# Region-masked attention: 32-row head slots, mask as extra contraction rows, heads in pairs

### What is the reference?

```python
B, T, C = x.shape                      # 8, 256, 128
H, R, K = 8, 16, 8                     # heads, region size, regions kept
qkv = x @ Wqkv + bqkv
q, k, v = ...                          # (B, H, Nr, R, Dh), Dh = 16, Nr = 16
q_avg, k_avg = q.mean(axis=3), k.mean(axis=3)
region_score = einsum('bhqd,bhkd->bhqk', q_avg, k_avg) * scale
_, topk_idx = top_k(region_score, K)
logits = einsum('bhnrd,bhnksd->bhnrks', q, k[..., topk_idx]) * scale
attn = softmax(logits.reshape(B, H, Nr, R, K * R))
out = einsum('bhnrk,bhnkd->bhnrd', attn, v[..., topk_idx])
return out.reshape(B, T, C) @ Wout + bout
```

### Which lines change?

Weights, bias and output weights go into zero-padded tiles that are cleared among the constants and loaded during the first attention. Region averages come from the region sums of x, projected. The region mask is written into rows 16 to 31 of each head's slot of q, against which k has a one-hot row per region, by a second bf16 matmul into the same PSUM tile. Scores contract 32 rows; heads go in pairs; probabilities are scaled by GpSimd before they are turned; v is the stationary operand and four heads write four groups of 32 rows of one tile. The bias of the output projection is added by GpSimd in `project2`.

```diff
+    (constants, VectorE)
+            nc.vector.memset(t.q2_w[:], 0.0).then_inc(t.padded, 1)      # also q2_b, q2_out
+            link(nc.vector.tensor_copy(t.identb[:], t.ident[:]))
+            link(nc.vector.tensor_reduce(t.same_batch[:], t.ident[:].rearrange("p (b r) -> p b r", b=B), X, ALU.add))
+            for i in range(4):
+                link(nc.vector.tensor_copy(t.region_hot[:, i, 16:32], hot[:]))
+    (first attention, SyncE: 16 small loads)
+    sp.wait_ge(t.padded, 3)
+    attention2_loads(nc, t, sp)
...
-def project2(nc, t, qkT, v, mask_tok, head, neg_head):
+def project2(nc, t, qT, kT, v):
...
+        chunks = [(1, g, c) for g in range(G) for c in range(4)] + [(0, g, c) for g in range(G) for c in range(4)]
         @block.gpsimd
-            nc.gpsimd.memset(w[:], 0.0).then_inc(zeroed, 1)
-            nc.gpsimd.memset(bias[:], 0.0).then_inc(zeroed, 1)
+            nc.gpsimd.memset(mask[:], 0.0).then_inc(zeroed, 1)
+            nc.gpsimd.memset(v[:].rearrange("p j h s -> p (j h s)"), 0.0).then_inc(zeroed, 1)
+            for g in range(4):
+                hb = t.h[:, 4 * g:4 * g + 4]
+                last = nc.gpsimd.tensor_tensor(hb, hb, rep(t.w["q2_ob"][:], 4), ALU.add)
...
         @block.tensor
+            def project(n):
+                a, g, c = chunks[n]
+                if n >= 4:
+                    pe.wait_ge(copied, n - 3)
+                nc.tensor.matmul(ps[n % 4][:], t.q2_w[:, a, g].rearrange("p i d -> p (i d)"), t.xT[:, 512 * c:512 * c + 512],
+                                 start=True, stop=False, skip_group_check=True)
+                regions = bcast(t.identb[:, 32 * c:32 * c + 32], RG)
+                extra = t.region_hot[:] if a == 1 else mask[:, g]
+                nc.tensor.matmul(ps[n % 4][:], extra.rearrange("p i s -> p (i s)"), regions,
+                                 start=False, stop=True, skip_group_check=True).then_inc(projected, 1)
+            # order: project 0-2; averages from xsum (4 matmuls); project 3-4; region scores (8, 32 rows);
+            #        project 5-7; v (16); wait masked; project 8-15
...
         @block.vector
-            for a in range(2):
-                dve.wait_ge(copied, 8 * a + 8)
-                for g in range(G):
-                    link(d.tensor_reduce(avg[:, a, g], qkT[:, a, g].rearrange("p (r k) -> p r k", k=RG), X, ALU.add))
-            for i in range(4):
-                ins = d.tensor_scalar(diag[:, :, i], ..., head[:, i:i + 1], None, ALU.mult)
-            for x in range(G * B):
-                link(d.max(top[:, x], rs[:, x]))
-                link(d.match_replace(rep8[:, x], top[:, x], rs[:, x], 3e38))
-            for x in range(4):
-                link(d.tensor_copy(mask_tok[:, 2 * x:2 * x + 2].rearrange("p a b k -> p (a b k)"), ps[4 + x][:]))
+            d.tensor_reduce(xsum[:], t.xT[:].rearrange("p (r k) -> p r k", k=RG), X, ALU.add).then_inc(summed, 1)
+            for i in range(4):
+                d.tensor_tensor(cross[:, i], ps[4 + i][:, 0:G * P]..., own, ALU.mult).then_inc(kept, 1)
+            d.tensor_reduce(rs[:], cross[:].rearrange("p i g b k -> p (i g) k b"), X, ALU.add).then_inc(kept, 1)
+            for x in range(8):
+                last = d.max(top[:, x], rs[:, x])
+            for x in range(8):
+                last = d.match_replace(rep8[:, x], top[:, x], rs[:, x], 3e38)
+            for i in range(4):
+                last = d.tensor_scalar(mask[:, :, i, 16:32], rep8[:, 2 * i:2 * i + 2], 2e38, NEG, ALU.is_lt, ALU.mult)
...
 attend2, @block.tensor
-                    last = nc.tensor.matmul(score[h % LEAD][:, j * S:j * S + S], qb[:, u, h // 4, h % 4, j * P:j * P + P],
-                                            kb[:, u, h // 4], start=True, stop=True)
+                    for e in range(2):
+                        if j == 0 and g >= 2:
+                            pe.wait_ge(exped, 2 * (g - 2) + e + 1)
+                        grp, i = slot_of(g, e)
+                        r = 32 * i
+                        mm = nc.tensor.matmul(score[g % 2][e][:, j * S:j * S + S], qT[r:r + 32, grp, b * S + j * P:b * S + j * P + P],
+                                              kT[r:r + 32, grp, b * S:b * S + S], start=True, stop=True)
...
-                for j in range(2):
-                    for tt in range(2):
-                        last = nc.tensor.matmul(mix[:, j * D + h * K:j * D + h * K + K], probT[:, h % 2, tt, j * P:j * P + P],
-                                                vb[:, u, tt, h * K:h * K + K], start=tt == 0, stop=tt == 1)
+                for tt in range(2):
+                    for i in range(4):
+                        g, e = 2 * m + i // 2, i % 2
+                        last = nc.tensor.matmul(mix[32 * i:32 * i + 32, half:half + S], v[:, 2 * b + tt, 4 * grp + i],
+                                                probT[:, g % 4, e, tt], start=tt == 0, stop=tt == 1)
+            # order for pair g: scores(g+2), turn_probs(g-1), mix_values of the four heads before, project_output per batch
 attend2, @block.vector
-                d.tensor_tensor(sm[:, h % 2]..., score[h % LEAD]..., region..., ALU.add).then_inc(masked, 1)
-                d.tensor_reduce(low[:, h % 2], sm[:, h % 2], X, ALU.min).then_inc(maxed, 1)
+                d.tensor_reduce(low[:, g % 3, e], score[g % 2][e][:].rearrange("p (j s) -> p j s", j=2), X, ALU.min).then_inc(maxed, 1)
+                d.reciprocal(inv[:, g % 3], rows[:, g % 3]).then_inc(inverted, 1)
+                d.tensor_copy(probT[:, g % 4, e].rearrange("p t s -> p (t s)"), turn[e][:]).then_inc(probT_ready, 1)
+            # order: row_max(g+1, 0), invert(g), row_max(g+1, 1), copy_turned(g-1, 0), copy_turned(g-1, 1)
 attend2, @block.gpsimd
+                pool.wait_ge(inverted, g + 1)
+                for e in range(2):
+                    p = prob[:, g % 3, e]
+                    nc.gpsimd.tensor_tensor(p, p, bcast(inv[:, g % 3, e], S), ALU.mult).then_inc(scaled, 1)
```

More of the change, by code:

```diff
@@ L1700, with attention2_loads @@
 NR = S // RG
-def project2(nc, t, qkT, v, mask_tok, head, neg_head):
+def attention2_loads(nc, t, sp):
+    wsrc = t.inp["L2_attn_Wqkv"].rearrange("c (a g i d) -> a c g i d", a=3, g=2, i=4)
+    bsrc = t.inp["L2_attn_bqkv"].rearrange("(a g i d) -> a i d g", a=3, g=2, i=4)
+    osrc = t.inp["L2_attn_Wout"].rearrange("(g i d) m -> i d g m", g=2, i=4)
+    n = 0
+    with nc.allow_non_contiguous_dma(reason="small weights, once"):
+        for a in range(2):
+            for g in range(2):
+                sp.dma_start(t.q2_w[:, a, g, :, 0:DH], wsrc[a, :, g]).then_inc(t.q2_in, 16)
+            for i in range(4):
+                sp.dma_start(t.q2_b[32 * i:32 * i + DH, a], bsrc[a, i]).then_inc(t.q2_in, 16)
+        for i in range(4):
+            sp.dma_start(t.q2_out[32 * i:32 * i + DH], osrc[i]).then_inc(t.q2_in, 16)
+    t.q2_count = 16 * 16
+def project2(nc, t, qT, kT, v):
     G = 2
@@ L1716, in project2 @@
+        avg = sb("avg", [P, 2, G, P])
+        cross = sb("cross", [P, 4, G, B, NR])
+        rs, top, rep8 = sb("rs", [P, 8, NR]), sb("top", [P, 8, TOP]), sb("rep8", [P, 8, NR])
+        mask = sb("mask", [P, G, 4, 32], BF16)
         ps = [ctx.enter_context(nc.psum_tensor(f"q2_ps{i}", [P, 512], F32)) for i in range(8)]
-        zeroed, w_in, projected, copied, v_copied, averaged, regions, masked, spread, chain_s = (
+        zeroed, summed, biased, projected, copied, averaged, avg_copied, crossed, kept, v_projected, v_copied, masked, topped, replaced = (
@@ L1722, in _ @@
+        HALF = 8
         @block.gpsimd
         def _(pool):
-            nc.gpsimd.memset(w[:], 0.0).then_inc(zeroed, 1)
-            nc.gpsimd.memset(bias[:], 0.0).then_inc(zeroed, 1)
[L1727 to L1732, removed]
-                for a in range(2):
-                    for g in range(G):
-                        sp.dma_start(w[:, a, g, :, 0:DH], wsrc[a, :, g]).then_inc(w_in, 16)
-                    for i in range(4):
-                        sp.dma_start(bias[32 * i:32 * i + DH, a], bsrc[a, i]).then_inc(w_in, 16)
+            nc.gpsimd.memset(mask[:], 0.0).then_inc(zeroed, 1)
[3 more added lines that the diff above has]
+                last = nc.gpsimd.tensor_tensor(hb, hb, rep(t.w["q2_ob"][:], 4), ALU.add)
+            last.then_inc(zeroed, 1)
+            pool.wait_ge(zeroed, 3)
@@ L1743, in _ @@
+            pe.wait_ge(t.q2_in, t.q2_count)
+            for n in range(3):
+                project(n)
+            pe.wait_ge(summed, 1)
             for a in range(2):
                 for g in range(G):
[L1745 to L1750, removed]
+                    last = nc.tensor.matmul(ps[4][:, P * (2 * a + g):P * (2 * a + g) + P], t.q2_w[:, a, g].rearrange("p i d -> p (i d)"),
+                                            xsum[:], start=True, stop=True)
@@ new lines, in _ @@
+            last.then_inc(averaged, 1)
+            for n in range(3, 5):
+                project(n)
+            pe.wait_ge(avg_copied, 1)
+            for g in range(G):
```

(199 more changed lines are left out.)

173 lines of the change are left out of this document (52 added, 121 removed).

### Where does the old version spend its time?

The page is one execution under the profiler, slowest core; times in us unless marked ns, Lnnn a source line. Parts: engine busy times, 40 slices in busy tenths (PEclk is TensorE's granted clock), DMA queues, the critical chain, the costliest instruction groups (busy, mean ns, idle before and its releaser), DMA issues. The chain is left out here.

```text
span 2198.2 us, 62694 instructions
## 1 busy us (share of the span) xinstructions
PE 1423.2 (65%) x23110; PEld 1179.4 (54%) x23110; DVE 1197.9 (54%) x3651; ACT 699.8 (32%) x2620; POOL 718.2 (33%) x1508
## 2 busy tenths in 40 slices
PE   0899315165515522699634997888888888888452
PEld 0566204121503311699614995677777777777332
DVE  1455763278225575477546665455555555555573
ACT  1555401132212410344342774322222222222431
POOL 4333222265130023455411222333333333333210
PEclk9999757599757755899856997655555555555565
DMA  5800016101710030599400000000000000000001
GB/s 106 310 1 1 1 26 184 39 0 41 236 29 1 0 153 25 166 323 322 166 3 1 1 1 1 1 0 0 0 0 0 0 0 0 0 0 0 1 0 39
DMA packets 116415, 119.58 MB, mean 54 GB/s; under 512 B 31197, under 2 KB 93218, under 8 KB 116274
## 3 DMA queue, kind: packets, MB, share of 16 engines
q1 hardware_dynamic: 88562, 98.64, 14.3%
q10 hardware_dynamic: 21120, 10.49, 1.6%
q0 software_dynamic: 6656, 9.55, 1.5%
HBM read 87.93 MB, written 34.87 MB: 56 GB/s over the span
## 5 line engine op out<-in xcount | busy, mean ns | idle before, releaser
L2264 POOL COPY r_states<-gs_h 128x16 f32 x256 | 54.3, 212 | 370.9 <-DVE gs_h L2240 370.9
L2255 POOL TENSOR_TENSOR gs_now<-gs_now 128x48 f32<-128x48 f32 x518 | 139.3, 269 | 41.1
L2172 PE MATMUL gs_r<-gs_h,r_wh 128*128 128x8 bf16 x2048 | 97.8, 174 | 84.1 <-DVE gs_h L2240 84.1
L2233 DVE TENSOR_TENSOR gs_rh<-gs_r,gs_h 128x16 f32<-128x16 f32 x256 | 68.6, 268 | 150.4 <-ACT gs_r L2200 150.4
L2240 DVE TENSOR_TENSOR_SCAN gs_h<-gs_weigh,gs_feed 128x48 f32<-128x48 f32 x256 | 66.0, 258 | 127.9 <-ACT gs_feed L2205 127.9
L2200 ACT ACTIVATE gs_r<-gs_r 128x16 f32<-128x16 f32 x256 | 47.1, 184 | 276.5 <-PE gs_r L2172 276.5
L2172 PEld LDWEIGHTS gs_r<-gs_h,r_wh 128*128 128x128 f16 x2048 | 74.8, 105 | 107.3 <-DVE gs_h L2240 107.3
L1501 POOL DMA_INDIRECT expert_rows<-e_yb,e_xb x96 | 95.4, 993 | 94.9 <-DVE e_yb L1636 92.6
L2172 PE MATMUL gs_c<-gs_rleft,r_wh 128*128 128x8 bf16 x3072 | 118.0, 168 | 0.0
L2172 PE MATMUL gs_r<-gs_hleft,r_wh 128*128 128x8 bf16 x3072 | 117.9, 168 | 0.0
L2172 PE MATMUL gs_z<-gs_hleft,r_wh 128*128 128x8 bf16 x3072 | 117.8, 168 | 0.0
(11 more groups left out here) (534 smaller groups left out, 3983.6 us busy)
## 6 DMA issues: line engine op xcount, KB each, us to landing
f_w<-in_experts_W_dram SPq DMA_DIRECT2D x96, 512.0 KB, 5.0
ex_xb<-sorted_in SPq DMA_DIRECT2D x40, 256.0 KB, 4.9
sorted_out<-ex_yb ACTq DMA_DIRECT2D x40, 256.0 KB, 5.1
tagged_in<-blank SPq DMA_DIRECT2D x12, 528.0 KB, 10.8
e_xb<-tagged_in SPq DMA_DIRECT2D x96, 66.0 KB, 4.5
sorted_in<-zeros SPq DMA_DIRECT2D x12, 512.0 KB, 8.4
f_rows<-expert_rows SPq DMA_DIRECT2D x8, 256.0 KB, 5.2
expert_rows<-e_yb,e_xb POOLq DMA_INDIRECT x96, 5.0
```

What stands on the lines that cost most here:

```text
L2172: last = nc.tensor.matmul(bank[g][i][:, m * B:m * B + B], t.wh_parts[wpart][:, g, k, m * P:m * P + P], parts[hpart][:, k * B:k * B + B], s ...
L2233: v.tensor_tensor(rh[:, i], r[:, i], now_h, ALU.mult).then_inc(rp_ready[0], 1)
L2255: g.tensor_tensor(now[k][:, slot].rearrange("p g w -> p (g w)"), full, full.bitcast(BF16)[:, 1:6 * W:2], ALU.subtract).then_inc(np_ready[k ...
L2264: g.tensor_copy(states[:, :, :, bass.ds(n, 1)].rearrange("p k b o -> p (k b o)"), h[:, (u + 1) % RH, :, 2]).then_inc(copied, 1)
```

### What were the times without the change?

| | |
|---|---|
| time, median of 3 runs | 2198.34 us (2198.21 to 2202.84) |
| the profiled execution's own time | 2199.99 us |
| its span | 2198.2 us |
| mean granted TensorE clock | 0.697 of full speed |
| busy share of the span: TensorE, VectorE, ScalarE, GpSimd | 65%, 54%, 32%, 33% |
| 1128 to 1154 us (q, k and v projections): span, TensorE busy, granted clock | 26.0, 16.74 us, 0.70 |
| 1154 to 1195 us (regions, mask): span, TensorE busy, VectorE busy, granted clock | 41.0, 12.13, 24.59 us, 0.58 |
| 1195 to 1341 us (heads): span, busy TensorE, VectorE, ScalarE, GpSimd, granted clock | 146.0, 145.61, 97.76, 106.65, 29.74 us, 0.99 |

### What was predicted before the run?

The prediction took a chain of waits to bound the first stretch, and TensorE, with VectorE as joint limit after the change, the second: 2198.3 - 30 - 32 + 2 = 2138 us, range 2115 to 2168.

### What happened to the run time?

Faster: a run takes 3.7% less time than it did.

The kernel with the change takes 2119.26 us (median of 4, 2117.11 to 2123.34) against 2200.59 us before (median of 4): ratio 0.9631, 95% interval 0.9617 to 0.9645, so about 81 us or 3.7% faster. The profiled execution took 2123.34 us, the slowest of its four, with a span of 2121.6 us, 76.6 us under that of before.

The account below looks back on a forecast made before the run.

Parts of the forecast that it names:

- The first stretch falls from 63 to 33 us: Clearing of the weight tile to first score: earlier loads, sums of x, no spread or copies; 30 us less.
- Second stretch 117 us: The 64 heads: 3.35 us per pair with waits, 107 for 32, plus 10 fill and drain; 117 instead of 149.
- TensorE and VectorE become joint limits: Per pair of heads in the second stretch: TensorE needs 3.0 us, VectorE 3.0 to 3.1, so both limit.
- Matmuls in different row or column groups overlap: Second stretch, as in the first attention: per pair 1.13 us of scores, and 0.55 of values with four 32-column groups.
- Without overlap 5.7 us a pair and 2214 us: Other side: 32-row and 32-column groups don't overlap; pair 5.7 us, second stretch 193, kernel about 2214; slower given 0.03.
- A granted clock that falls once TensorE has gaps: Milder miss: gaps of TensorE in each pair lower its clock, taking back some 10 to 25 us.
- the 2 us forecast for them: Start of the kernel: the new constants add about 2 us.

Follow-up runs that it names:

- run 8: Not a label of a run: the words say that 8 independent `max` operations on 128 x 16 elements take 0.71 us.

### Why was the prediction right, and where it missed?

The time came out at 2119.3 us, inside the forecast range of 2115 to 2168 and 19 us under the forecast 2138.

**Main cause.** TensorE had waited for 38 of the first 65 us and now waits for 2, and behind that each head takes 1.65 instead of 2.22 us, because TensorE's steps for it became shorter and the mask add left VectorE. Of 76.6 us between the two traces, 37.4 came from the first stretch (projections, ranking and mask, to the first score), 35.9 from the second (the heads, to the last add into the stream), 4.5 from behind them, and 1.2 went the other way. In the first stretch TensorE was busy for about as long (26.5 and 25.3 us). Its waits were 9.4 us for the small loads, 12.1 for the region sums and their scaling, 8.6 for the ranking, and 8.1 for the spread of the mask and the copies. In the second TensorE had been full, with 0.94 us of scores, 0.44 of turns and 0.81 of values for a head; these became 0.53, 0.52 and 0.25. Both halves of the change are needed there: with the values' column groups taken away as well as the scores' row groups the stretch, measured to the next layer's first turn, is 162.3 instead of 122.9 us, 39.4 longer (one run; 37.2 of it come with the column groups), and with the mask add put back on VectorE 157.2, 34.3 longer, of which some 25 are the add's, by a batch at nearly full clock, and the rest the clock's. Either undoes nearly all of the gain (158.6 before the change), so the two sizes don't add.

**"The first stretch falls from 63 to 33 us": right in kind, 7 us too small.** It fell to 25.9 us. Two terms were mis-sized. The chunk of a projection with its additional bf16 pass was put at 1.4 us: consecutive chunks start 1.07 us apart at full clock and 2.26 and 2.12 us for the first two, at half clock, which is 19.6 us for 16 and not 22. The rest, v, averages and a gap, was put at 11 us and took 6.3: 3.6 for v, 1.6 for the averages and the region scores, 1.2 up to the first score. The ranking adds nothing to it, because it ends 1.0 us before v does; it fell from 7.9 to 2.0 us, as 16 of each of `max` and `match_replace` became 8, which no longer wait for one another, and at its old length it would have held TensorE back by some 5 us (an estimate from these times). Two of the causes that the forecast named were run alone: with 12 small loads put back at the start of the block the stretch grew by 7.1 us, and with the regions ranked from projected q and k, and q projected a second time for it, by 13.2 us. What the dropped mask spread and the dropped copies bring was not run alone; the 8.1 us that TensorE waited for them are read from the trace.

**"Second stretch 117 us": the size was right, in part by luck.** It took 116.5 us, 3.30 us for each pair where 3.35 was forecast. But the forecast had 3.0 to 3.1 us of work on two joint limits and 0.3 of waits, and the traces show 2.86 and 2.59 us of work and some 0.45 of waits. The saving was 35.9 and not 32, because the stretch before, to its last add, was 152.4 and not 149 us.

**"TensorE and VectorE become joint limits": this step failed.** Neither was full. TensorE's own steps, from start to start, come to 1.06 for scores, 1.03 for turns, 0.50 for values and 0.27 for the output, 2.86 us of 3.30, and giving each pair 0.67 us more score time cost 0.27 us. VectorE was busy 31.42 of 40 us, 2.59 a pair: the forecast added up the durations of its operations, which come to 2.97 us a pair, but neighbouring operations overlap in the records. The mask add, 1.33 us more of VectorE per pair, cost 0.79 us at nearly full clock. What is left of the pair is waiting from engine to engine. In the same 40 us the weight loads sat idle for 14 us: 6.2 waiting for nothing that the profile shows, 3.0 for ScalarE's copy of the mixed values, 2.8 for its exponentials; VectorE waited 8.6 us for turns. Which link of the loop over maximum, exponential, scaling and turn sets the pair was not tested. The table by windows has TensorE busy for 38.12 of 40 us after the change and 40.00 of 40 before, which looks like the same limit; weight loads show the difference, 25.89 against 37.37 us of 40. The Trainium skill, page Perfetto Trace Analysis, section Identifying the Most-Contended Engine, says that a matmul's busy share is no good measure of the distance to the roofline and names the achieved share of peak FLOPs (MFU) and the busy share of weight loads instead. These traces agree with the second, with 93% where TensorE was the limit and 65% where it had room; as the loads have other shapes after the change (32 rows or 32 columns), it is a sign and not a measure.

**"Matmuls in different row or column groups overlap": right, but the columns matter far more here.** The 16 value passes of four heads take 1.00 us in four column groups and 3.46 us without, 3.5 times. The scores of a pair take 1.06 us in row groups and 1.73 without, but over the whole second stretch that is only 2.2 us. The Trainium skill, page TensorE: Matmul & The Clock Gate, Part 3, gives 2.38 times for three tiles of 32 columns at 512 moving columns. The 3.5 times here, for four at 256, is in line with it and somewhat more for each tile (0.87 against 0.79).

**"Without overlap 5.7 us a pair and 2214 us": wrong.** With no groups at all a pair took 4.74 us and the kernel 2155.6 us. The forecast doubled the recorded time of the overlapped scores and took four times that of the values, 2.2 us each; a pass without overlap takes 0.216 us from start to start, so the 8 passes of a pair cost 1.73 us in either.

**"A granted clock that falls once TensorE has gaps": it fell, briefly.** After gaps in the first pairs TensorE ran at 0.50 of full speed (1.2 GHz) for some 20 of 116 us. With scores over 128 rows it stayed at 1.00 there, and the first output add came 3.6 us sooner although each pair had more work, so the fall cost at least that much. As 20 us at half clock can lose no more than some 10 us of work (an estimate), it stayed at or below the low end of the 10 to 25 us named. Whether the rows in use or the shorter wait at the start (0.16 us against 1.77 after the change) held the clock there is open. With the mask add put back it fell several times, and single batches took 21.09 instead of 16.34 us.

**Not foreseen.** The recurrent stage behind the attention, which the change doesn't touch, took 647.0 instead of 652.0 us. It does not come from the new constants and tiles alone: put into the kernel before without being used, they left the stage at 654.6 us and made that kernel 0.16% slower (0.07% to 0.25%), near the 2 us forecast for them. So 4.5 us of the gain are owed to no term of the forecast. The stage's 256 products of reset gate and state last 180 ns or about 281 ns each, and the mean is 268 to 278 ns with the old attention and 230 to 246 with the new in all traces. Why is open.

### What carries over to other kernels?

Relieving one engine only moves the limit to the next: here the add had to leave VectorE (as rows of a contraction that was padded anyway), which with the add was 95% busy, and the value passes had to overlap, or a pair of heads took 4.74 us, where it had taken 4.45 before the change. Rank or select from sums of the input if the projection is linear, because the chain then starts with the block and hides behind the projections. And before counting on the overlap of small matmuls, add up TensorE's steps from start to start: overlap pays only where these fill the period.

### What did the runs show of the hardware?

- Independent `max` operations on 128 x 16 elements run 8 in 0.71 us; on 64 x 16, in a chain of waits with `match_replace`, one `max` came every 0.47 us.
- A change from 32-row scores to 128-row turns left the weight loads idle for 0.33 us ("issue"), one from the turns back to 32 rows, or on to 32 columns, 0.17 us; between 128-row scores and turns that gap was not there.
- A pass of 256 columns took 0.216 us from start to start when it used the whole array; 16 of them in four column groups took 1.00 us together.
- The granted clock fell to 0.50 in the first 20 us of the second stretch in all four kernels with 32-row scores (0.62 and 0.50 in the first two windows of 10 us after the change, 0.60 and 0.50 with late loads), and stayed at 1.00 in both kernels whose scores use 128 rows. TensorE's first wait inside the stretch was 1.77 to 2.49 us in those four and 0.16 us in these two, so the rows in use and the gap are not told apart.
